# A state-space layer with a feed-forward part: the last bias as a one-row TensorE product, and three additions in other slots

### What is the reference?

```python
x = x + ssm(layernorm(x))        # selective scan, 64 states per channel, then (y + x*Dp) @ w_out
x = x + ffn(layernorm(x))
# ssm, for each token:
h = exp(delta * A) * h + (delta * xn) * B
y = sum over the states of h * C
# ffn:
s = x @ Win + bin_                          # 256 -> 64
h = relu(s[..., None] * W1 + b1)            # 64 x 16
g = einsum('btmh,mh->btm', h, W2) + b2
out = g @ Wout + bout                       # 64 -> 256
```

### What was edited?

bout is loaded as one row instead of into all 128 partitions. GpSimd's addition of it to x1 and the semaphore x1_biased are dropped. Behind the product with Wout, TensorE adds into the same PSUM tile the product of a row of ones (the last row of dtr_t, set to 1 at the start for another bias) with that row. The final sum y_out goes from slot 11 to 12, the first half of the mixing product from slot 13 to 14, and x1's sum from slot 13 to 14, where its statistics are.

```diff
-    MIX, ADD_X = (13, 14), (13, 14, 15)
+    MIX, ADD_X = (14,14), (14,14,15)
...
-    SUM_G, BIAS_G, SUM_F, ADD_X1 = (9, 10), 10, 12, 11
+    SUM_G, BIAS_G, SUM_F, ADD_X1 = (9, 10), 10, 12, 12
...
                 if slot == SUM_F:
                     pe.wait_ge(*st.of(g_made, -2))
-                    mm(post[:, 0:D], g_t[:, :], fout_sb[:, 0, :], start=True, stop=True).then_inc(f_summed.handle, 1)
+                    mm(post[:, 0:D], g_t[:, :], fout_sb[:, 0, :], start=True, stop=False)
+                    mm(post[:, 0:D], dtr_t[RANK:RANK + 1, :], bout_sb[RANK:RANK + 1, :], start=False, stop=True)\
+                        .then_inc(f_summed.handle, 1)
...
-            act.dma_start(bout_sb[:, :], bout.to_broadcast([P, D])).then_inc(late_weights.handle, 16)
+            act.dma_start(bout_sb[RANK:RANK + 1, :], bout).then_inc(late_weights.handle, 16)
...
                 if slot == ADD_X1:
                     dve.wait_ge(*st.of(f_summed, -2))
-                    dve.wait_ge(*st.of(x1_biased, -2))
                     dve.wait_ge(*st.of(out_stored, -3))
                     dve.tensor_tensor(y_out[:, :], post[:, 0:D], x1_tile[:, :], ALU.add).then_inc(out_made.handle, 1)
...
                 carry(st, 0, 1)
-                if r == LAG:
-                    pool.wait_ge(late_weights.handle, 16 * WEIGHT_LOADS)
-                if is_tile(r - 2):
-                    pool.wait_ge(*st.of(x1_normed, -2))
-
-                    x1_tile = x1_of(st, -2)
-                    pool.tensor_tensor(x1_tile[:, :], x1_tile[:, :], bout_sb[:, :], ALU.add)\
-                        .then_inc(x1_biased.handle, 1)
                 if old:
                     rest_of_dx(pool, st)
```

More of the change, by code:

```diff
@@ L254, in build @@
         x1_normed = sig("x1_normed", 2)
-        x1_biased = sig("x1_biased")
         x1_turned = sig("x1_turned")
```

### Where does the old version spend its time?

How to read it: one execution, slowest core, us unless ns; L and a number is a source line. 1 busy time by engine, 2 the same in 40 slices (tenths; PEclk the granted TensorE clock), 3 DMA queues, 4 the chain that set the end, 5 groups by cost and what they waited for, 6 DMA issues and landing times.

```text
span 758.1 us, 16971 instructions; the slowest of 8 cores (754.2 to 758.1 us)
## 1 busy us (share of the span) xinstructions
PE 655.7 (86%) x6560; PEld 344.1 (45%) x6560; DVE 696.8 (92%) x599; ACT 654.4 (86%) x990; POOL 559.1 (74%) x306
## 2 busy tenths in 40 slices
PE   2455989899898999999899989989999999899895
PEld 2312445454454545444454545445454544444463
DVE  6459999999999999999999999999999999989981
ACT  3468998999999999999989999999999999798933
POOL 8719869797988889797988979798887959602100
PEclk9999999999999999999999999999999999999997
DMA  4332222222222222222222222222221222121000
GB/s 92 82 100 75 54 71 57 60 68 59 77 52 78 60 64 62 64 70 53 82 58 67 60 59 76 55 77 58 72 62 56 63 61 71 39 75 33 25 16 15
DMA packets 72146, 46.95 MB, mean 62 GB/s; under 512 B 56057, under 2 KB 62650, under 8 KB 71994
## 3 DMA queue, kind: packets, MB, share of 16 engines
q1 hardware_dynamic: 70718, 44.62, 21.3%
q10 hardware_dynamic: 1348, 1.25, 0.7%
HBM read 34.11 MB, written 11.73 MB: 60 GB/s over the span
## 4 chain that ended last, share of the span: by engine, by line
DVE 46%; issue 18%; POOL 16%; PE 9%; ACT 8%; SPq 2%; DMA 1%; ACTq 1%; DVEq 0%; POOLq 0%
DVE state L972 39%; POOL sp_t L372 4%; POOL delta_parts_sb L377 4%; POOL delta_parts_sb L375 4%; POOL state L1130 3%; PE y_ps L632 3%; ACT decay L782 3%; ACT hidden L902 2%; PE input_ps L593 2%; PE exponent_ps L574 1%; DMA x_in<-in_x 1%; POOL dx_rows L1145 1%; DVE sp_c L351 1%; SPq L464 1%; ACT delta_parts_sb L848 1%
## 5 line engine op out<-in xcount | busy, mean ns | idle before, releaser
L972 DVE TENSOR_TENSOR_SCAN state<-decay,state 128x1040 f32<-128x1040 f32 x256 | 615.8, 2431 | 11.2 <-ACT decay L782 7.7
L769 ACT ACTIVATE state<-input_ps 128x1024 f32<-128x1024 f32 x248 | 277.4, 1119 | 48.4 <-PE input_ps L593 45.0
L632 PE MATMUL y_ps<-state,c_cols 128*32 128x128 f32 x3968 | 280.9, 411 | 27.8 <-DVE y_tok L988 23.2
L782 ACT ACTIVATE decay<-exponent_ps 128x1024 f32<-128x1024 f32 x252 | 262.2, 1040 | 3.6 <-PE exponent_ps L574 3.2
L574 PE MATMUL exponent_ps<-delta_rows,a_rows 128*128 128x256 bf16 x1008 | 153.8, 275 | 32.9 <-ACT decay L782 32.0
L632 PEld LDWEIGHTS y_ps<-state,c_cols 128*32 128x32 f32 x3968 | 125.2, 119 | 112.0 <-issue 81.2
L593 PE MATMUL input_ps<-dx_rows,b_rows 128*128 128x512 bf16 x504 | 154.9, 390 | 6.7 <-DMA dx_rows<-dx_parts 3.5
L1130 POOL COPY state<-state 128x64 f32<-128x64 f32 x56 | 96.0, 1714 | 75.0 <-DVE state L972 75.0
L574 PEld LDWEIGHTS exponent_ps<-delta_rows,a_rows 128*128 128x128 bf16 x1008 | 87.0, 98 | 107.1 <-ACT decay L782 83.6
L593 PEld LDWEIGHTS input_ps<-dx_rows,b_rows 128*128 128x128 bf16 x504 | 28.9, 98 | 116.8 <-issue 87.2
L342 POOL TENSOR_SCALAR x_ln<-x,moments,rstd 128x256 f32<-128x256 f32 x14 | 67.4, 4814 | 1.5
(11 more groups left out here) (128 smaller groups left out, 566.5 us busy)
## 6 DMA issues: line engine op xcount, KB each, us to landing
b_rows<-b_parts SPq DMA_DIRECT2D x128, 72.0 KB
delta_rows<-delta_parts SPq DMA_DIRECT2D x256, 36.0 KB
dx_rows<-dx_parts SPq DMA_DIRECT2D x124, 72.0 KB
b_parts<-b_parts_sb SPq DMA_DIRECT2D x64, 48.0 KB, 2.0
delta_parts<-delta_parts_sb SPq DMA_DIRECT2D x32, 96.0 KB, 2.6
dx_parts<-dx_parts_sb SPq DMA_DIRECT2D x60, 48.0 KB, 2.0
x_in<-in_x SPq DMA_DIRECT2D x16, 128.0 KB, 2.3
x_res<-in_x SPq DMA_DIRECT2D x16, 128.0 KB, 2.4
```

What stands on the lines that cost most here:

```text
L632: last = mm(y_ps[32 * g:32 * g + 32, 0:P], c_cols[:, kp, t, :], state[:, kp, :, 1 + G * (2 * s + n) + g], start=(s == 0 and n == 0), stop= ...
L769: act.activation(state[:, (k + 1) % 2, :, 1 + 2 * G * s:1 + 2 * G * (s + 1)], filled[:, :].rearrange("p (t d) -> p d t", t=2 * G), ACT.Copy)\
L782: act.activation(decay[:, s % 4, :, 1:W], exponent_of(st, k, s)[:, :].rearrange("p (d t) -> p d t", t=TC), ACT.Exp).then_inc(decay_made.ha ...
L972: dve.tensor_tensor_scan(stretch, decay[:, s % 4, :, :].rearrange("p d t -> p (d t)"), stretch, 0.0, ALU.mult, ALU.add).then_inc(scanned.h ...
```

### How long did it take before?

| | before |
|---|---|
| median of 3 runs | 760.48 us |
| the profiled execution | 759.93 us |
| its span, slowest of 8 cores | 758.1 us (754.2 to 758.1) |
| VectorE busy | 696.8 us (92%) |
| TensorE busy, products | 655.7 us (86%) |
| ScalarE busy | 654.4 us (86%) |
| GpSimd busy | 559.1 us (74%) |
| 256 scans of VectorE | 615.8 us, mean 2431 ns |

### What was predicted before the run?

VectorE, busy 92% of the span in the middle of the run, was taken to bound the kernel. 0.4 us kept in each of 14 tiles makes 5.6 us, less about 0.4 us: 5.2 us, so 755.3 us, range 750.5 to 760.0 us.

### Did it help?

The kernel now needs 1.1% more time.

The change made the kernel slower: 768.25 us (768.14 to 768.74) against 760.75 us in the same comparison, a ratio of 1.0113 (1.0101 to 1.0126). The profiled execution took 768.14 us, its span is 766.3 us (cores from 762.7 to 766.3), and the mean granted clock of TensorE lies between 0.972 and 0.977 on the eight cores; before it was 0.975 to 0.988.

What follows compares the result with a forecast made beforehand.

Steps and rivals of the forecast that it cites:

- VectorE's wait of 0.69 us per tile before y_out: Once per tile VectorE waits for GpSimd's bias sum, 7.7 us in 11 waits; the change was to remove it.
- y_out, a slot later: y_out comes one scan later, so that TensorE's added product is off VectorE's path.
- 0.4 of these 0.69 us per tile: Gain counted as kept after what is given back; 14 tiles make 5.6 us.
- TensorE's added work of up to 0.5 us: In slots 14 to 16 the added product and the adjacent mixing products delay TensorE's work by up to 0.5 us.
- the slack of the decay for slot 16: Decay made at 438.14, scan starts at 439.32: 1.18 us, so 0.69 us earlier and 0.5 us later just meet.
- The product was put at 0.3 us: TensorE's one more product of 256 columns, some 0.3 us by half of the present pair's 0.59 us.
- a slower end: TensorE's products reach ScalarE's decays 0.3 us per tile later than VectorE gained, plus longer tail: 764.5 us; slower by over 0.2%: 0.10.
- A cost of 0.4 us: Longer product chain behind the last tile, about 0.4 us, taken off the 5.6 us gain.

### Why was the prediction wrong?

The forecast was 755.3 us, by removing VectorE's wait of 0.69 us per tile before y_out; the kernel took 768.25 us, 7.5 us more than before.

**The main cause** is the one-row product. VectorE had hardly any lead to give: a tile's work passes from VectorE's copy of y_tok in slot 8 through TensorE and ScalarE to the scan input of slot 0 of the next tile, and before the change that input was complete only 0.20 us ahead of its scan. The product went into that stretch of TensorE and takes 0.7 us there. Put in with the old slots it made the kernel 5.7 us slower (765.69 against 759.97 us), with TensorE at full clock but for at most one fall. With the new slots it made the kernel 6.7 us slower (767.20 against 760.54 us), where both kernels had two useless products (dead products) on TensorE ahead of its wait for y_tok, which kept its clock from falling. Beside it, the new slots let TensorE's clock fall to half, in 5 of the 12 middle tiles of the slowest core and in 2 or 3 on the others.

By the median of the eight cores the 12 middle tiles took 517.0 us before, 517.7 us with the slots moved and the dead products, 523.9 us with the product in addition, and 526.0 us in the changed kernel, which has no dead products. So of 9.0 us the moved slots are 0.7, the product 6.2 and the clock 2.1 us. On the slowest core of each execution it is 519.3, 517.7, 524.8 and 528.5 us, or -1.6, 7.1 and 3.7 us. The product is the largest part either way.

**What the wait before y_out was.** Right: it was GpSimd's sum, and on the profiled core it went, all 7.7 us of it. Right too: y_out, a slot later, no longer waited in the middle of the run. But 0.69 us was the wait of that core, of one more, and of a third in some tiles. On five others it was 0.43 us, and a tile took 43.15 to 43.2 us instead of 43.45, so there was less to gain than the profile of the slowest core shows.

**The step that failed** is that 0.4 of these 0.69 us per tile were counted as kept, with TensorE's added work of up to 0.5 us said to just fit. It rested on the slack of the decay for slot 16, which is slot 0 of the next tile: the decay was ready 1.18 us ahead of its scan. That scan waits for something else as well, the last unit of its input; in the kernel before, this was complete at 439.12 us and the scan began at 439.32 us, so 0.20 us was all the slack there was. The wait before y_out had run beside the chain from y_tok's copy in slot 8 through TensorE and ScalarE to that input, and hid it. With the slots moved, GpSimd's sum kept and the clock held up by the dead products, 0.42 us of waiting for the input had taken the place of the wait before y_out. A tile took 43.3 to 43.4 us on all cores, against 43.45 us on the two slowest cores before and 43.15 to 43.2 us on five others. So an idle time of 7.7 us was worth 1.6 us over the 12 tiles of the slowest core (519.3 against 517.7 us), less than nothing by the median of the cores (517.0 against 517.7 us), and nothing in the whole kernel's time (760.54 against 759.49 us).

**A term that was mis-sized.** The product was put at 0.3 us, as half of a pair of passes with Wout. That pair is one whole product over 256 columns, which the profile shows as two instructions, and the added product is such a pair too. From the start of the product with Wout to its next work TensorE now needs 1.15 instead of 0.43 us, so the one-row product costs 0.7 us of TensorE; with a second one put in, which added 11.9 us to the kernel, each took 0.63 us from start to start. That its operands have one row saves nothing. The Trainium skill, "TensorE: Matmul & The Clock Gate", section "Why this matters for your kernels", says that a single product over 32 rows takes as long as one over 128. The traces agree and go further: one row was no cheaper (0.69 us for its two instructions, 0.59 to 0.70 us for the two over 128 rows).

**What was not thought of: the clock.** With y_out's wait gone, VectorE waited at the input of slot 0 instead (0.96 us), and in slot 8 TensorE, further ahead than before, stood 1.35 to 1.7 us for y_tok instead of 0.87 us. In 5 of the 12 tiles the granted clock then fell from 1.00 to 0.50, 2.4 to 1.2 GHz, for about 3.4 us. With the slots moved alone the wait was 1.81 us, the clock fell in 11 tiles, and the kernel took 768.47 us; about 1 us of dead products ahead of the same wait shortened it to 0.85 us, the clock stayed up, and the kernel took 760.54 us. Without dead products other cores of that kernel had tiles of 43.1 to 43.4 us until the first fall and of 44.4 to 44.7 us from it on, so a fall costs about 1.1 us. It seems to sustain itself, as the fall came in tile after tile: the slow stretch makes the input of slot 0 late (VectorE waits 0.64 to 0.68 us instead of 0.42 us), and so VectorE comes late to the next y_tok. This loop is argued from the rows, not tested. By the section "What's actually happening" of the same page of the Trainium skill, TensorE's clock depends on how busy it has been recently; the traces agree, as the level fell behind idle time and stayed up when part of that time was filled.

**The other way.** The forecast named a slower end, TensorE late to ScalarE's decays by 0.3 us per tile more than VectorE gained, at 764.5 us. (The terms that it names, over its 14 tiles and with 0.4 us for the last, would make 765.1 us.) That was the mechanism, at a chance that was too low; what came late was the input as well as the decays, and the clock came on top.

**The last tile.** A cost of 0.4 us was forecast for the longer chain. From the last copy of y_tok to the end of the span it was 18.4 us instead of 17.2 us, by the slowest core and by the median of the cores.

**What stays open.** Waits of the same length did not always bring the clock down: 1.70 us did at 245 us of the changed kernel's trace and did not at 379 us. Which of the moved slots makes a tile 0.2 us longer than on most cores before was not tested; y_out, the mixing products and x1's sum were always moved together. Why two cores ran the kernel before at 43.45 us per tile and five at 43.15 to 43.2 us is open too. The dead products were not put into the kernel before, and the product was not tried in another slot.

### What carries over to other kernels?

Before an idle time is counted as a gain, look at everything that the scan, copy or product behind it waits for: another input may have been ready only 0.2 us ahead, and then that is all there is to gain. Look at the other cores too, as the slowest one may show the longest wait. A small product on an engine that sets the pace costs the full time of its columns, however few its rows. When work moves so that TensorE runs further ahead of its partner, look at the granted clock in short pieces of the trace (2 us here): its mean over the run hardly shows the falls (0.974 and 0.975 for the two dies, against 0.986 and 0.982 before).

### What did the runs show that had not been expected?

A wait of TensorE under 2 us (1.81 us, busy 0.42 of 2 us) was followed by a stretch of 3.4 us at half clock, in 11 tiles in a row of the kernel with the slots moved alone, and filling about 1 us of it with useless products made that kernel 7.9 us faster. The eight cores, with the same program, kept two different paces before the change: 43.45 us per tile on two, 43.15 to 43.2 us on five, one changing from the first to the second. GpSimd's instructions take very different times with the same work: the bias sum took 0.72 us in the step of the kernel before in which VectorE stood still beside it, and 2.74 us beside scans, in the same execution on five other cores. Taking that sum away, 16 of them, made little difference to the scans (615.8 us before, 614.2 us after).
